# Cross-attention of a decoder layer: two batches of value products per pair of heads in place of three, with 16 exponential tiles kept in place of 12

## The edit

`PT` gets four more slots, in the place of weights that are no longer needed. The tables PV_ODD and PV_EVEN hold two batches for a pair of heads in place of three, with the same tiles in all, and the strings of STEPS are rewritten: of units 0, 1 to 5, and 6; the last one stays. The number of E and M steps of each string is unchanged.

```diff
@@ -916,7 +916,7 @@
     "MB": W_AT, "qpart": W_AT + 6432, "qraw": W_AT + 9504, "x2": W_AT + 11552,
     "q_first": E_AT + 2 * ESLOT + 9728, "q_second": E_AT + 2 * ESLOT + 11776,
     "Qg0": B_AT, "Qg1": B_AT + 2048, "Qg2": C_AT, "Qg3": C_AT + 2048,
-    "PT": DA_AT, "X": H_AT, "den": H_AT + 4096,
+    "PT": DA_AT, "PT_far": E_AT + 2 * ESLOT, "X": H_AT, "den": H_AT + 4096,
     "half": HC_AT, "nmax": HC_AT + 128, "mrest": HC_AT + 256,
     "mcols": DUT_AT + 12832,
     "sel": OWN_BASE + 20064, "wo": OWN_BASE + 512, "w": OWN_BASE + 4608, "ug": OWN_BASE + 12800, "c0_row": OWN_BASE + 18944,
@@ -1026,8 +1026,8 @@
         rt = here("root_table", [P, 8])
         eps = rt[:, 4:5]
         norm = Norm1(nc, ctx)
-        PB = 12
-        PT = here("PT", [P, PB, HP, CH])
+        PB, NEAR = 16, 12
+        PT_near, PT_far = here("PT", [P, NEAR, HP, CH]), here("PT_far", [P, PB - NEAR, HP, CH])
         NM = HP * LT
         half, nmax = here("half", [P, 2, NM, 2]), here("nmax", [P, NM])
         mrest, mcols = here("mrest", [P, NM]), here("mcols", [P, NM, P])
@@ -1150,12 +1150,12 @@
             old, new = [(u - 1, i) for i in old if u], [(u, i) for i in new]
             return [x for both in zip_longest(old, new) for x in both if x]
 
-        PV_ODD = (((7, 8), (0, 1)), ((9, 10), (2, 3)), ((11, 12), (4, 5)))
-        PV_EVEN = (((6, 7), (0, 1)), ((8, 9, 10), (2, 3, 4)), ((11, 12), (5, 6)))
+        PV_ODD = (((7, 8, 9), (0, 1, 2)), ((10, 11, 12), (3, 4, 5)))
+        PV_EVEN = (((6, 7, 8), (0, 1, 2)), ((9, 10, 11, 12), (3, 4, 5, 6)))
         PV_LAST = (((7, 8, 9), (0, 1)), ((10, 11, 12), (2, 3, 4)), ((), (5, 6)), ((), (7, 8)), ((), (9, 10)),
                    ((), (11,)), ((), (12,)))
-        STEPS = ["MMMMMMMMMMEMEEMEEMEMEEMVMMVMEMEVMEMEEM"] + ["EMEEMEEMVMEMEEEMVMEMEEEMV"] * (U - 3) + [
-            "EMEEEMEMVEMEEEVEEEMEV", "EEEEEVEEEVEEEVVEEVVV"]
+        STEPS = ["MMMMMMMMMMEMEEMEEMEMEEMVMMMEMEVMEMEEM"] + ["EMEEMEEMEEMVMEMEEMEEMEMV"] * (U - 3) + [
+            "EMEEEMEMEMEVEEEEEMEV", "EEEEEVEEEVEEEVVEEVVV"]
         pv_rank, pv_count = {}, 0
         for u in range(U):
             for b in range(STEPS[u].count("V")):
@@ -1166,6 +1166,11 @@
         for j in range(KT * U):
             i = held.index(min(held))
             pt_slot[j], pt_after[j], held[i] = i, held[i], pv_rank[divmod(j, KT)]
+
+        def exps_of(u, t):
+
+            i, rows = pt_slot[KT * u + t], krows(t)
+            return PT_near[0:rows, i] if i < NEAR else PT_far[0:rows, i - NEAR]
 
         def rows_of(u):
             lo = HP * 2 * HD * (u % PER_G)
@@ -1357,7 +1362,7 @@
                         act.wait_ge(s["b_done"], j + 1)
                         if pt_after[j]:
                             act.wait_ge(s["pv_done"], pt_after[j])
-                        act.activation(PT[0:krows(t), pt_slot[j]], pB[j % NBANK][0:krows(t)], ACT.Exp).then_inc(
+                        act.activation(exps_of(u, t), pB[j % NBANK][0:krows(t)], ACT.Exp).then_inc(
                             s["p_done"], 1)
                         if t == 1 and u > 1:
                             x_from_psum(u - 2)
@@ -1626,7 +1631,7 @@
                     for e in range(HP):
                         row = rows_of(u).start + 2 * HD * e
                         mm = pe.matmul(pX[row:row + 2 * HD, :], V1[0:krows(t), t, HP * u + e, :],
-                                       PT[0:krows(t), pt_slot[KT * u + t], e, :], start=(t == 0), stop=(t == KT - 1),
+                                       exps_of(u, t)[:, e, :], start=(t == 0), stop=(t == KT - 1),
                                        skip_group_check=True)
                     mm.then_inc(s["pv_done"], 1)
 
```

## What the kernel has to compute

```python
scores = jnp.einsum('bhqd,bhkd->bhqk', Q, K) * scale
scores = scores - slopes[h] * (query_pos - key_pos)
m = jnp.max(scores, axis=-1, keepdims=True)
e = jnp.exp(scores - m)
attn = e / (1.0 + jnp.sum(e, axis=-1, keepdims=True))
out = jnp.einsum('bhqk,bhkd->bhqd', attn, V)   # 16 heads of 16 values, 1601 keys
```

## Baseline

| what | value |
|---|---|
| device time, median of 3 | 438.53 us |
| profiled execution, span of its slowest core | 435.7 us |
| spans of the 8 cores | 432.4 to 435.7 us |
| busy share: PE, DVE, ACT, POOL | 91%, 84%, 74%, 40% |
| value products, L1628 | 416 matmuls of 128 partitions, 31.0 us busy, mean 384 ns |
| exponentials, L1360 | 104, 56.3 us busy, mean 596 ns |
| maxima, L1822 | 64, 61.3 us busy, mean 988 ns |
| outputs of a pair copied, L1297 | mean 469 ns |
| joined maxima, L1831 | mean 154 ns |
| first and last value batch | from 332 us to 413 us |

### One profiled run, no edit

One profiled execution on the slowest core, in us unless ns is written; L12 is line 12 of the kernel. 1 busy time (PEld: TensorE's weight loads), 2 busy tenths in 40 slices (PEclk: granted clock), 3 DMA queues, 4 the chain that ended last, 5 costly groups with the idle time before them and its releaser, 6 DMA issues.

```text
span 435.7 us, 7262 instructions; the slowest of 8 cores (432.4 to 435.7 us)
## 1 busy us (share of the span) xinstructions
PE 395.3 (91%) x2733; PEld 246.2 (57%) x2733; DVE 366.3 (84%) x404; ACT 320.7 (74%) x477; POOL 174.1 (40%) x127
## 2 busy tenths in 40 slices
PE   3999979766699999999999999999999999999994
PEld 2544434524566666666666666658774555555573
DVE  1884999999988899999999999998388988887343
ACT  1558999989996979797979797960435677787443
POOL 0010069586778166666666666690030100000000
PEclk9999989987699999999999999999999999999999
DMA  6576300134070001010102010199428992000000
GB/s 171 141 190 231 90 0 0 61 82 79 6 153 7 2 1 50 2 50 0 50 2 49 2 50 2 68 182 140 75 66 128 137 215 59 2 2 2 0 2 27
DMA packets 23008, 28.03 MB, mean 64 GB/s; under 512 B 7938, under 2 KB 18531, under 8 KB 22564
## 3 DMA queue, kind: packets, MB, share of 16 engines
q1 hardware_dynamic: 21628, 26.57, 27.8%
q0 software_dynamic: 144, 0.82, 1.4%
q10 hardware_dynamic: 1200, 0.14, 0.2%
HBM read 23.41 MB, written 4.12 MB: 63 GB/s over the span
## 4 chain that ended last, share of the span: by engine, by line
PE 49%; DVE 19%; issue 15%; ACT 8%; DMA 4%; POOL 2%; DVEq 0%; SPq 0%; POOLq 0%; ACTq 0%
DVE weighted L1784 8%; PE tiled_ps L1487 8%; PE pv_ps L1628 6%; PE max_ps L1557 5%; PE exp_ps L1592 5%; PE sum_ps L1504 4%; PE in_ps L302 4%; PE out_ps L1525 3%; DVE h L1807 3%; PE v_ps L1538 2%; PE z_ps L346 2%; PE in_ps L312 2%; DMA w_in<-in_WinT 2%; DVE S L771 2%; DMA scratch_kd<-kpart 1%
## 5 line engine op out<-in xcount | busy, mean ns | idle before, releaser
L1784 DVE TENSOR_TENSOR weighted<-tiled_ps,duT 128x1024 f32<-128x1024 f32 x112 | 129.9, 1209 | 7.0 <-PE tiled_ps L1487 6.9
L1487 PEld LDWEIGHTS tiled_ps<-ident,decay 128*128 128x128 f32 x888 | 96.4, 141 | 49.0 <-ACT decay L1314 32.8
L1314 ACT ACTIVATE decay<-S,A 128x896 f32<-128x896 f32 x120 | 114.5, 1037 | 1.9 <-DVE duT L864 1.9
L1487 PE MATMUL tiled_ps<-ident,decay 128*128 128x128 f32 x888 | 110.6, 276 | 2.0 <-DVE duT L864 2.0
L1360 ACT ACTIVATE PT<-exp_ps 128x512 f32<-128x512 f32 (+1 forms) x104 | 56.3, 596 | 24.9 <-PE exp_ps L1592 24.5
L1822 DVE TENSOR_REDUCE half<-max_ps 128x1 f32<-128x802 f32 x64 | 61.3, 988 | 10.4 <-PE max_ps L1557 10.0
L1504 PE MATMUL sum_ps<-weighted,Bm 128*2 128x512 f32 x448 | 58.3, 592 | 4.4 <-DVE weighted L1784 4.4
L1404 POOL TENSOR_TENSOR hC<-h,C_spread 128x512 f32<-128x512 f32 x26 | 30.9, 1189 | 56.2 <-DVE h L1807 56.2
L1807 DVE TENSOR_TENSOR_SCAN h<-dA,dBu 128x514 f32<-128x514 f32 x32 | 44.4, 1389 | 1.0
L1393 POOL TENSOR_TENSOR dBu<-du_own,B_spread 128x1024 f32<-128x1024 f32 x16 | 38.2, 2393 | 1.7 <-DMA B_spread<-scratch_bcd 1.7
L1592 PE MATMUL exp_ps<-Qg,Kg 102*128 102x256 bf16 (+1 forms) x208 | 33.7, 273 | 0.7 <-DVE Qg L1836 0.7
(11 more groups left out here) (207 smaller groups left out, 573.0 us busy)
## 6 DMA issues: line engine op xcount, KB each, us to landing
Kg<-scratch_kd SPq DMA_DIRECT2D x24, 200.1 KB
scratch_kd<-kpart SPq DMA_DIRECT2D x6, 384.0 KB, 5.1
B_spread<-scratch_bcd SPq DMA_DIRECT2D x8, 256.0 KB, 4.0
xT<-in_xT_before SPq DMA_DIRECT2D x4, 451.0 KB, 9.2
C_spread<-scratch_bcd SPq DMA_DIRECT2D x7, 256.0 KB, 3.7
mask_first<-in_mask SPq DMA_DIRECT2D x1, 1601.0 KB, 13.0
ctx<-in_ctxT SPq DMA_DIRECT2D x3, 512.0 KB, 10.9
pos_all<-in_kpos SPq DMA_DIRECT2D x1, 800.5 KB, 8.4
```

Of the source, the lines that this page charges most:

```text
L1314: act.activation(E[:, q % EB, d, :], S[:, d, p * SW:(p + 1) * SW], ACT.Exp, scale=A[:, d, n:n + 1]).then_inc(s["exp_done"], 1)
L1487: mm = pe.transpose(tiled[p % TB][:, j, d * P:(d + 1) * P], E[:, (SPANS * n + b * SPANS // NB) % EB, d, at:at + P], keep["ident"][:])
L1784: dve.tensor_tensor(W[:, p % WB], tiled[p % TB][:], duT[:, 2 * i:2 * i + 2, :], ALU.mult).then_inc(s["mult_done"], 1)
```

## Expected

TensorE was taken as the attention's limit, busy for all 29.25 us. Units 1 to 5 lose 3.3 us together, unit 6 about 0.5 us, unit 0 near zero: 3.7 us slower, 442.2 us, range 437.6 to 445.0 us.

## On the chip

Change in run time: +1.3%.

The changed kernel took 444.06 us (443.81 to 444.76, 4 runs). Its ratio to the kernel before, run beside it on the same chip, is 1.0133 with a 95% interval of 1.0108 to 1.0159: 5.8 us slower (4.7 to 7.0). The profiled execution has a span of 442.0 us on its slowest core.

What follows compares the result with a forecast made beforehand.

Steps and rivals of the forecast that it cites:

- The saved boundary: In each unit, one batch fewer saves about 0.24 us, 1.7 us over seven units.
- The waits in units 1 to 5: In both longer runs of units 1 to 5, TensorE waits for the engines behind it, about 1.1 us a unit.
- older waits: In units 1 to 5, each unit gets rid of 0.2 us of older small waits.
- Unit 0: The first unit of the attention stays near zero change.
- Unit 6: The last of the seven units, with seven and six E steps in two runs, loses about 0.5 us.
- the second run's wait: Ahead of the turning: matmul, maxima, joining and GpSimd chain end near 2.75 us, where TensorE alone comes at about 2.2.
- The ScalarE term: First run: the seventh E step waits for the fourth exponential and 0.47 us copy, near 3.0 us against TensorE's 2.4.

## Afterwards

### Why the prediction was right in direction and short in size

In what follows, a run is the row of steps between two value batches. An E step makes scores for ScalarE's exponentials, with three buffers; a ring item makes scores for VectorE's maxima, or turns the finished maxima, with two buffers. The attention stretch goes from the first to the last copy of turned maxima.

The main cause of the measured outcome: with two value batches in place of three, the runs of score steps between the batches became longer than the score buffers and the engines behind them allow, and TensorE, which stood idle for only 0.01 of 29.25 us in the middle units before, now waits once in each run. With ScalarE's exponentials and VectorE's maxima both made light, the attention stretch was 65.8 us with the change and 67.3 us without; with both at full work it was 74.9 and 69.0 us. So TensorE's own way through the stretch is 1.5 us shorter with the change, and what the full work of the two engines adds to it grew from 1.7 to 9.1 us: 7.4 less 1.5 is the 5.9 us lost, which fit the ratio of 1.0133 (1.0108 to 1.0159) of the whole kernel. Of the 1.5 us only about 0.6 us are saved boundaries. The rest, an estimated 0.9 us at 0.43 us for eight, are 16 value matmuls that moved behind the last turning, where they cost nothing, as TensorE had stood idle there for 0.83 us.

**The direction, slower, and its mechanism were right.** The prediction said that the saved batch boundaries would be outweighed by waits in the longer runs: for ScalarE in the first, for the maxima in the second. Both are there. With the maxima alone made light, the second runs fell from 3.98 to 3.35 us and the first stayed at 3.76 us, and 4.9 of the 9.1 us went; the other 4.2 us went only with light exponentials too. (In units 1 to 6 ScalarE's part was 4.7 us; unit 0 took 0.6 us more with both engines light than with the maxima alone light, as ScalarE's 1.28 us load of its table came later there.) With the new slots alone, the old batches and order put back, the ratio to before was 0.9982, so the slots bear nothing of it.

**The size was short: 3.7 us forecast, 5.8 us measured; the time, 444.06 us, lay in the range of 437.6 to 445.0 us.** Four terms of the sum missed:

- *The saved boundary, put at 0.24 us a unit.* With both engines light, two middle units took 19.11 us without the change and 18.90 us with it: 0.10 us a unit. A boundary was worth about the forecast on TensorE itself (0.14 us for the start of a batch, 0.11 us for a longer first step behind it), but in the second run 0.13 us went to the turning of the maxima, which took 0.57 in place of 0.44 us even there. Over the whole stretch the gain was 1.5 us, near the forecast 1.7, but by luck: the seven boundaries gave about 0.6 us of it, and the rest came from the 16 matmuls that moved behind the last turning.
- *The waits in units 1 to 5, put at 1.1 us a unit.* In units 2 to 5 they were 1.45 us: 21.80 us for two units at full work against 18.90 us light. The first run was put at 3.6 us and took 3.76 and 3.92 us, since the E step that has waited costs 0.39 and not 0.22 us, and the fourth exponential came up to 0.2 us later. The second was put at 3.8 us and took 3.98 us. With 0.23 us of older waits gone, as forecast, such a unit lost 1.1 us and not 0.65 us. Unit 1, whose first run holds no copy of outputs, lost 0.2 us: 0.9 us of waits in place of 0.6 us, less 0.1 us saved.
- *Unit 0, put at zero, lost 1.0 us.* VectorE is the limit there: eleven maxima of 0.93 us back to back, a copy of 0.70 us and a joining of 0.15 us are 11.1 of the 11.93 us that this unit took before, and the value batches stood between its ring items in three parts. In the changed kernel (here core 0) VectorE waits 0.68 and 1.26 us in it, the longer time during the batch of 16 matmuls (1.85 us); before, its waits were 0.25, 0.34 and 0.25 us. The timeline of VectorE in the changed kernel:

```profile
326.02 5.49 DVE L1827 TENSOR_REDUCE half<-max_ps 128x1 f32<-128x802 f32 x6
332.19 2.79 DVE L1827 TENSOR_REDUCE half<-max_ps 128x1 f32<-128x802 f32 x3 [0.68 <-PE max_ps L1562]
...
337.21 0.99 DVE L1827 TENSOR_REDUCE half<-max_ps 128x1 f32<-128x802 f32 x1 [1.26 <-PE max_ps L1562]
```

  With light maxima alone this unit took 11.21 in place of 12.95 us. The cause was read from the trace and this run; unit 0 with its old batches alone was not run.
- *Unit 6, put at 0.5 us, lost 0.2 us* by the same marks: its waits cost 1.2 us more than before, and the shorter part ahead of the last turning, with both engines light 8.17 in place of 9.18 us, gave 1.0 us back, which the sum did not have.

**One cause was named too narrowly.** The prediction put the second run's wait down to the chain of joining and GpSimd's four operations. That chain does end where it was put: the turning started 2.79 us into the run, 2.75 us were forecast (the four terms named for it add up to 2.67 us; the rest are the short gaps between them). But it is not what the run costs. With the turning moved one item later, out of that chain's reach, the run took 4.07 in place of 3.98 us and the kernel was no faster (ratio to before 1.0142 against 1.0133): VectorE's maxima stand right behind it. Five ring items lie in that run, two buffers hold them, and three maxima in a row end at 3.35 us (356.39 to 359.74), so that the last item can't start earlier whatever GpSimd does. In the moved form that item started 3.41 us into the run and in the changed kernel at 3.64 us (360.03 less 356.39), so GpSimd's chain by itself holds back at most about 0.2 us of the run, and the moved form loses that again, as its last item is the turning, 0.66 us after a wait against 0.34 us for an ordinary one. With everything light the last item started at 3.01 us, so an estimate from these three starts gives VectorE's maxima 0.4 us of the wait and GpSimd's chain 0.2 us. Before, the middle batch of 1.0 or 1.4 us gave VectorE the time. The number of ring items between two batches is the larger cause; the GpSimd chain lies just in front of it.

**The ScalarE term was right in its mechanism and in the part of it that was tested.** Seven E steps with three buffers make the seventh wait for the fourth exponential, and the 0.47 us copy lay in that chain. With the copy moved to where ScalarE waits for TensorE, each of units 2 to 5 was 0.47 us shorter and unit 6 0.09 us longer, 1.8 us less in all; the whole kernel's times, 443.6 to 446.5 us, were too scattered to show it. That the rest of the wait is the exponentials' is shown by the light kernels: with the maxima light the first run still took 3.76 us, and with the exponentials light too it took 3.00 us. An order with fewer E steps between two of these batches wasn't tried.

The Trainium skill says in "Perfetto Trace Analysis", section Identifying Performance Opportunities, that a gap which repeats on the engine that should be saturated can mean too few buffers in PSUM. By that, the trace agrees for the first gap, which comes ahead of the seventh E step (three buffers) in each of the units shown. The second comes ahead of the turning, where the chain names GpSimd; with the turning moved one item later it stays and the chain names VectorE's maxima, which the ring of two buffers waits for.

### What to carry to other kernels

Where one engine feeds two others through small rings of buffers, its long independent blocks are the time in which the others catch up. Before blocks are merged to save boundaries, take each run between them and compare TensorE's own time with (steps minus buffers) times the consumer's time, fixed chains and side work of the consumer included; a saved boundary of 0.1 to 0.25 us is soon lost to a wait of 0.6 to 0.9 us. To learn what such a merge is worth at best, make the consumers light in both versions: it splits the outcome in gain and waits with two runs. Count the work between the marks in both versions too, as work that moved past the last mark looks like a gain.

### What the runs showed of the hardware

- Value matmuls of 256 columns into four column groups took 1.00 us for a batch of 16, 1.43 us for 24 and 1.86 us for 32. The 24 took 1.43 us both with all exponentials in one place (the kernel before) and with them in two places of memory (the changed kernel).
- After a wait for another engine, a pair of E matmuls held the chain for 0.39 us against 0.22 us in a stream, and the four transposes of the turning for 0.63 us against 0.44 us. So here a wait cost about 0.2 us more than its own length. The Trainium skill states in "TensorE: Matmul & The Clock Gate", section Step-by-step: what each phase is for, that a single isolated matmul can't hide its drain while a stream of them does; the 0.39 and 0.22 us agree with that.
- GpSimd's four operations on 128x4 elements took 0.20 us each, but 1.04 us as a chain, with 0.05 to 0.08 us between two: the gaps among them are nearly a quarter of it.
